# Two attention head loops: zero products taken out, the mask product moved behind the scores

## The chip, the cores and the metric

The kernel is one program on all 8 cores of a Trainium2 chip. Two cores share one sequence of the batch, and the cores exchange nothing while they run. Each core has five engines that run their own instruction streams and meet at semaphores: PE (TensorE, matrix products into PSUM), DVE (VectorE), ACT (ScalarE), POOL (GpSimd) and SP (which issues the DMAs). PE loads a stationary operand (LDWEIGHTS, listed as PEld) and then streams a moving operand against it (MATMUL). The time of an execution is the device time of the slowest core, in microseconds (us).

## The reference

The reference runs a stream of shape (4, 256, 256) through four attention layers and four feed-forward layers, with a normalisation at each boundary. The change touches the two causal attentions with 16 heads of width 16: the first attention of the program (called rope here, since it turns queries and keys) and the last (called bias). Both compute, per head, for every query row i and key row j

```
scores = q @ k.T * 16**-0.5
scores[j > i] = -inf
probs = softmax(scores)          # max subtracted, divided by the row's sum
out   = probs @ v
```

In the rope layer a core computes all 256 query rows; in the bias layer it computes 128 of them, its own half.

## The kernel before, in words

`program` runs eight layers one after the other, each in a block of its own with a boundary (normalisation and transposes) ahead of it. Layer 0 is `causal_attention(..., "rope", True, ...)` and layer 6 is `causal_attention(..., "bias", False, ...)`: the same function with two shapes. The order on every engine is the order in which the code issues; no scheduler moves it. Loads of a layer's weights are issued at its boundary, so nothing outside a layer is tied to a fixed time.

After the projections (and, in rope, the rotation) keys stand transposed in `kT` and queries in `qT`, both in an fp32 form of PE. Then comes the head loop, the only part that the change touches. Per head it is a pipeline over three engines:

- PE, `score(h)`: the scores of head h into one of three PSUM banks. The rope layer has `spans` of query tiles: tile 0 against the first 128 keys (columns 0 to 127), tile 1 against all 256 keys (columns 128 to 383), so W = 384 columns. The bias layer has one span, W = 256. The causal mask (0 or -1e30, bf16) is added by a product of the bf16 unit matrix `identb` with `mask`. In rope the mask's columns are a triangle, a block of zeros and a triangle again (`causal_mask`).
- DVE, `maxima(h)`: waits for `scores_ready` and reduces each span to the negated row maxima.
- ACT: exponentials of the span with the maxima as bias and the row sums on the side, then `probs_ready`.
- PE: transposes of the probabilities, W / 128 of them (L863).
- DVE: copies the transposed probabilities from PSUM to SBUF (L988).
- PE, `weigh(h)`: products with the values, 16 columns each (L846); every one appears in the trace as two loads and two products, since the operands are fp32.

In iteration h PE issues the scores of head h + 2, then one product with an all-zero operand (`keep_busy`, L97, 128 x 512, result unused), then waits for the probabilities of head h and transposes them, then weighs head h - 1 after a wait for DVE's copy. DVE reduces head h + 2 and copies head h. ACT takes heads in turn, two buffers deep.

Of the kernel before, what the change touches and what calls it, by code (L numbers as in the profile page):

```python
# [27 lines left out]
P = 128  # L28
# [5 lines left out]
NH, HD = 16, 16  # L34
# [663 lines left out]
def causal_attention(core, tag, rope, opening):  # L698
# [10 lines left out]
    KCH = NKV if rope else CH  # L709
    RQ, RK = 32, 128  # L710
    NQ = TPB if rope else 1

    spans = ((0, 0, 1), (1, P, 2)) if rope else ((0, 0, 2),)
    W = sum(n for _, _, n in spans) * P
    with Stage(core, tag) as st:
        if rope:
# [20 lines left out]
        mask = st.sb("mask", [P, W], BF16)  # L737
# [6 lines left out]
        qT = st.sb("qT", [P, CH, NQ * P], F32R)  # L744
        kT = [st.sb(f"kT{e}", [P, KCH, S], F32R) for e in range(2)]
# [7 lines left out]
        SB, TB, OB, YB, XB = 0, 3, 5, 6, 7  # L753
# [8 lines left out]
        ps = st.ps([P, 8, BANK])  # L762
# [18 lines left out]
        def _(pe):  # L781
# [20 lines left out]
            if rope:  # L802
                for k in range(KC):
                    pe.matmul(ps[:, YB, S:2 * S], w_kva[:, k, :], core.xT[:, k, :], start=k == 0, stop=k == KC - 1)
                for k in range(KC):
                    last = pe.matmul(ps[0:RQ, YB, 0:S], w_qa[:, k, :], core.xT[:, k, :], start=k == 0, stop=k == KC - 1)
# [3 lines left out]
                for t in range(TPB):  # L810
                    last = pe.matmul(tiles(YB, 2 * NKV * HD)[:, t, :], kva[:, t * P:(t + 1) * P], w_kvb[:],
                                     start=True, stop=True)
                last.then_inc(k_ready, 1)
                for t in range(TPB):
                    last = pe.matmul(tiles(XB, D)[:, t, :], qa[:, t * P:(t + 1) * P], w_qb[:], start=True, stop=True)
# [15 lines left out]
            def score(h):  # L831

                bank = SB + h % 3
                pe.matmul(ps[:, bank, 0:W], core.identb[:], mask[:], start=True, stop=False)
                for i, (t, c, n) in enumerate(spans):
                    last = pe.matmul(ps[:, bank, c:c + n * P], qT[:, h // 2, t * P:(t + 1) * P],
                                     kT[h % 2][:, h * KCH // NH, 0:n * P],
                                     start=False, stop=i == len(spans) - 1)
                last.then_inc(scores_ready, 1)

            def weigh(h):
                pe.wait_ge(pt_sb, h + 1)
                kv, pT = h * NKV // NH, probsT[:, h % 2, :]
                for t, c, n in spans:
                    for m in range(n):
                        last = pe.matmul(ps[:, OB, t * D + h * HD:t * D + (h + 1) * HD], pT[:, c + m * P:c + (m + 1) * P],  # L846
                                         v[:, m, kv, :], start=m == 0, stop=m == n - 1)
                return last
# [3 lines left out]
            pe.wait_ge(kT_odd, 1)  # L852
            pe.wait_ge(qT_sb, 1)
            score(0)
            score(1)
            pe.wait_ge(qT_sb, 2)
            for h in range(NH):
                if h + 2 < NH:
                    score(h + 2)
                core.keep_busy(pe, ps[:, YB, :], 1)  # L860
                pe.wait_ge(probs_ready, h + 1)
                for m in range(W // P):
                    last = pe.transpose(ps[:, TB + h % 2, m * P:(m + 1) * P], probs[:, h % 2, m * P:(m + 1) * P],  # L863
                                        core.ident[:])
                last.then_inc(pt_ready, 1)
                if h:
                    weigh(h - 1)
            weigh(NH - 1).then_inc(o_ready, 1)
            pe.wait_ge(o_sb, 1)
            for k in range(KC):  # L870
                for t in range(NQ):
                    last = pe.transpose(ps[:, XB, (k * NQ + t) * P:(k * NQ + t + 1) * P], o[:, t, k * P:(k + 1) * P],
                                        core.ident[:])
            last.then_inc(ot_ready, 1)
            pe.wait_ge(ot_sb, 1)
            for t in range(NQ):
                for k in range(KC):
                    pe.matmul(tiles(YB, D)[:, t, :], oT[:, k, t * P:(t + 1) * P], w_out[:, k, :], start=k == 0, stop=False)
                last = pe.matmul(tiles(YB, D)[:, t, :], ones[:], biases[:, len(bias_names) - 1, :], start=False, stop=True)
# [1404 lines left out]
```

## Time and profile before

| | us |
|---|---|
| three runs | 879.18, 942.49, 873.33 |
| their median | 879.18 |
| profiled execution, its own time | 874.23 |
| its span on the slowest core (core 4) | 872.3 |
| spans of the eight cores | 862.4 to 872.3 |
| PE busy, share of the span | 779.1, 89% |
| weight loads busy, share | 656.6, 75% |
| DVE busy, share | 547.8, 63% |
| ACT busy, share | 381.2, 44% |

The span is the time from the first to the last instruction of the slowest core; the execution's own time also holds what lies around it, 1.9 us here. Busy shares are averages over eight layers with different limits, so the share of an engine says little about one loop. The trace names an instruction by line, engine and operation, and gives its start, its duration and the idle time of its engine before it with what ended that idle time. Products are pipelined on PE: a record's duration contains the way through the array, so the pace of PE is read from start to start and not from durations. The granted clock is given as a share of full speed: 1.00 is 2.4 GHz and 0.50 is 1.2 GHz.

### The profile page before, as it was taken

To read this page: it belongs to the slowest core of one execution; us is meant where nothing else is said; L and a number is where in the kernel's file an instruction comes from. 1 tells how busy PE (TensorE), PEld (TensorE's weight loads), DVE (VectorE), ACT (ScalarE), POOL (GpSimd) and SP (SyncE) were. 2 spreads that over 40 slices of the span, in tenths; PEclk is the share of its full clock that TensorE was granted. 3 is DMA by queue.
4 is the path that set the end of the run, shared out by engine and by line. 5 is a ranking of instruction groups with operands and counts; after the bars stand their busy time and mean duration, and the time that the engine had idled before them with its cause. 6 is when DMAs were issued, how large, how long until landed. Compare 5 with 4: busy or idle time off the path is not lost. (4 is left out here: it accounts for less than half of the span.)

```text
span 872.3 us, 18547 instructions; the slowest of 8 cores (862.4 to 872.3 us)
## 1 busy us (share of the span) xinstructions
PE 779.1 (89%) x7533; PEld 656.6 (75%) x7562; DVE 547.8 (63%) x1249; ACT 381.2 (44%) x850; POOL 118.0 (14%) x100
## 2 busy tenths in 40 slices
PE   7888998789999999999999995787989999889597
PEld 3766995468888888888888884553469999647386
DVE  2646996967476767575757643365368888656143
ACT  2524662244454545454545431332147666344132
POOL 1000001541322222222222000000000000010000
PEclk9978998997999999999999998889979999999699
DMA  1006652111010101010100000320146666200773
GB/s 46 2 1 163 168 136 50 53 55 57 2 57 20 57 20 56 20 57 20 57 20 2 21 2 19 109 60 0 31 145 182 183 182 185 83 1 1 194 194 85
DMA packets 54414, 60.93 MB, mean 70 GB/s; under 512 B 8389, under 2 KB 43834, under 8 KB 54202
## 3 DMA queue, kind: packets, MB, share of 16 engines
q1 hardware_dynamic: 54330, 59.75, 24.0%
q8 instruction: 60, 0.98, 0.5%
q14 instruction: 24, 0.20, 0.1%
HBM read 59.61 MB, written 0.13 MB: 68 GB/s over the span
## 5 line engine op out<-in xcount | busy, mean ns | idle before, releaser
L97 PE MATMUL psum<-blank 128*128 128x512 bf16 x386 | 113.3, 433 | 19.1 <-PEq L102 7.4
L97 PEld LDWEIGHTS psum<-blank 128*128 128x128 bf16 x408 | 42.2, 109 | 72.0 <-issue 38.0
L1823 ACT COPY dh_Z<-psum 128x256 f32<-128x256 f32 x96 | 35.1, 373 | 114.2 <-PE psum L1614 111.6
L1966 DVE SCALAR_TENSOR_TENSOR dh_conv<-psum,dh_w,dh_conv 128x255 f32<-128x255 f32 (+2 forms) x144 | 59.9, 471 | 25.5 <-ACT dh_conv L1785 24.9
L272 POOL TENSOR_TENSOR b_rstd<-b_ve,minus_half 128x2 f32<-128x2 f32 (+1 forms) x18 | 12.6, 698 | 433.1 <-DVE b_ve L222 431.3
L478 PE MATMUL psum<-m_x_h,m_w_h 128*128 128x256 f32 x308 | 64.7, 293 | 1.4 <-DVE m_w_l L563 1.4
L478 PE MATMUL psum<-m_x_l,m_w_h 128*128 128x256 f32 x308 | 63.8, 290 | 0.0
L478 PE MATMUL psum<-m_x_h,m_w_l 128*128 128x256 f32 x308 | 63.4, 288 | 0.0
L547 ACT ACTIVATE m_silu<-psum 128x256 f32<-128x256 f32 (+1 forms) x104 | 36.9, 355 | 60.5 <-PE psum L478 60.3
L2024 DVE COPY_PREDICATED dh_ZT<-dh_masks,psum 128x256 f32<-128x256 int32 x96 | 43.1, 489 | 24.0 <-PE psum L1648 22.5
L1614 PE MATMUL psum<-ident,dh_ZT 128*128 128x128 f32 x384 | 52.4, 281 | 3.7 <-DVE dh_ZT L2024 3.5
L1638 PEld LDWEIGHTS psum<-dh_Z,dh_AT 64*64 64x64 f32 (+1 forms) x1408 | 46.0, 131 | 10.5 <-ACT dh_Z L1823 8.1
L1648 PE MATMUL psum<-dh_ZT,dh_X 64*64 64x32 f32 (+2 forms) x1408 | 51.5, 217 | 1.2 <-ACT dh_X L1831 1.1
L1648 PEld LDWEIGHTS psum<-dh_ZT,dh_X 64*64 64x64 f32 (+1 forms) x1408 | 45.9, 131 | 8.5 <-issue 3.1
L1638 PE MATMUL psum<-dh_Z,dh_AT 64*64 64x32 f32 (+2 forms) x1408 | 51.6, 217 | 0.6
L478 PEld LDWEIGHTS psum<-m_x_h,m_w_h 128*128 128x128 f32 x308 | 49.6, 198 | 2.5 <-DVE m_x_l L631 1.2
L478 PEld LDWEIGHTS psum<-m_x_l,m_w_h 128*128 128x128 f32 x308 | 49.9, 199 | 0.0
L478 PEld LDWEIGHTS psum<-m_x_h,m_w_l 128*128 128x128 f32 x308 | 49.6, 198 | 0.0
L1614 PEld LDWEIGHTS psum<-ident,dh_ZT 128*128 128x128 f32 x384 | 44.3, 146 | 5.3 <-DVE dh_ZT L2024 5.1
L496 PE MATMUL psum<-m_w_h 128*128 128x256 f32 (+1 forms) x170 | 44.8, 294 | 2.0 <-DVE m_w_l L649 1.7
L496 PE MATMUL psum<-m_w_l,m_w_h 128*128 128x256 f32 (+1 forms) x170 | 43.7, 282 | 0.0
L496 PE MATMUL psum<-m_w_h,m_w_l 128*128 128x256 f32 (+1 forms) x170 | 43.6, 282 | 0.0
(411 smaller groups left out, 1802.2 us busy)
## 6 DMA issues: line engine op xcount, KB each, us to landing
m_w<-in_ffn SPq DMA_DIRECT2D x50, 384.0 KB, 3.4
m_w_all<-in_ffn SPq DMA_DIRECT2D x50, 256.0 KB, 4.7
dh_w<-in_w_head SPq DMA_DIRECT2D x8, 780.0 KB, 4.6
m_w_down<-in_ffn SPq DMA_DIRECT2D x38, 128.0 KB, 4.0
dh_w_gate<-in_w_gatehead SPq DMA_DIRECT2D x8, 384.0 KB, 5.3
dh_w_out<-in_w_ohead SPq DMA_DIRECT2D x8, 384.0 KB, 3.1
df_w<-in_ffn SPq DMA_DIRECT2D x6, 384.0 KB, 6.6
m_w_down<-in_ffn SPq DMA_DIRECT2D x32, 64.0 KB, 3.3
```

Of the source, the lines that this page charges most:

```text
L97: pe.matmul(bank, self.blank[:, 0:P], self.blank[:], start=True, stop=True)
L272: pool.tensor_tensor(rstd[:], ve[:], core.minus_half[:, 0:nt], ALU.pow).then_inc(pow_out, 1)
L478: last = pe.matmul(gu[:, j % GUS, g, :], a[:, g * KC + k], b[:, k, :], start=n == 0 and k == 0, stop=n == len(products) - 1 and k == KC - 1)
L496: last = pe.matmul(acc[:, g % ACCS, n, :], a[lo:hi, n * P:(n + 1) * P], b[lo:hi, :], start=g in starts.get(j, []) and n == 0 and m == 0, s ...
L547: act.activation(silu[:, j % 3, :], gu[:, j % GUS, 0, :], ACT.Silu).then_inc(silu_ready, 1)
L1614: last = pe.transpose(tile_of(L, n, P), ZT[g % 3][:, n, :], core.ident[:])
L1638: last = pe.matmul(halves(q)[od, n % GH, packed_ev], AT[g % 3][ev, n, od], Z[ev, n, packed_ev], start=True, stop=True)
L1648: last = pe.matmul(halves(q)[ev, n % GH, packed_ev], X[od, n, ev], pairs(zt, LEVELS[lv], 1)[:, 0] if ev == od else zt[:, 0], start=True, s ...
L1823: act.copy(packed(Z[:, q * GH:(q + 1) * GH, :], m), pairs(L[:, q, :].rearrange("p (n c) -> p n c", n=GH), m, 0)).then_inc(s["z_ready"], 1)
L1966: last = dve.scalar_tensor_tensor(out, src, tap_of(m, c, TAPS - 1 - back), out, ALU.mult, ALU.add)
L2024: dve.copy_predicated(pairs(ZT[g % 3][:, q * GH:(q + 1) * GH, :], m, 1), packed(mask_of(1 + lv, GH), m), packed(halves(q), m)).then_inc(s[ ...
```

## The change

Three things change, all on PE, in the head loop of `causal_attention`.

1. The `keep_busy` product of each iteration is gone, in both layers: 16 per layer.
2. In `score`, the score products come first (the first of them opens the accumulation of the bank) and the mask product comes last and closes it. The semaphore `scores_ready` is raised by the mask product instead of the last score product.
3. In the rope layer the mask product covers only the two diagonal blocks: columns 0 to 127 and 256 to 383, as one product with a 2 x 128 pattern. The block of zeros between them is left out. In the bias layer the mask keeps its 256 columns.

```diff
             def score(h):
 
                 bank = SB + h % 3
-                pe.matmul(ps[:, bank, 0:W], core.identb[:], mask[:], start=True, stop=False)
                 for i, (t, c, n) in enumerate(spans):
-                    last = pe.matmul(ps[:, bank, c:c + n * P], qT[:, h // 2, t * P:(t + 1) * P],
-                                     kT[h % 2][:, h * KCH // NH, 0:n * P],
-                                     start=False, stop=i == len(spans) - 1)
-                last.then_inc(scores_ready, 1)
+                    pe.matmul(ps[:, bank, c:c + n * P], qT[:, h // 2, t * P:(t + 1) * P],
+                              kT[h % 2][:, h * KCH // NH, 0:n * P], start=i == 0, stop=False)
+                if rope:
+                    diagonal = lambda ap: ap.rearrange("p (b c) -> p b c", c=P)[:, 0:3:2, :]
+                    pe.matmul(diagonal(ps[:, bank, 0:W]), core.identb[:], diagonal(mask[:]), start=False,
+                              stop=True).then_inc(scores_ready, 1)
+                else:
+                    pe.matmul(ps[:, bank, 0:W], core.identb[:], mask[:], start=False, stop=True).then_inc(scores_ready, 1)
...
             for h in range(NH):
                 if h + 2 < NH:
                     score(h + 2)
-                core.keep_busy(pe, ps[:, YB, :], 1)
                 pe.wait_ge(probs_ready, h + 1)
```

The order of PE's products around one steady head of the rope loop, before (weigh, scores, zero product, transposes, weigh):

```order
L846 MATMUL psum<-rope_v,rope_probsT 128x16 x3
L834 MATMUL psum<-rope_mask,identb 128x384
L836 MATMUL psum<-rope_kT,rope_qT 128x128
L836 MATMUL psum<-rope_kT,rope_qT 128x256
L97 MATMUL psum<-blank 128x512
L863 MATMUL psum<-ident,rope_probs 128x128 x3
L846 MATMUL psum<-rope_v,rope_probsT 128x16 x3
```

and now:

```order
L849 MATMUL psum<-rope_v,rope_probsT 128x16 x3
L835 MATMUL psum<-rope_kT,rope_qT 128x128
L835 MATMUL psum<-rope_kT,rope_qT 128x256
L839 MATMUL psum<-rope_mask,identb 128x2x128
L865 MATMUL psum<-ident,rope_probs 128x128 x3
L849 MATMUL psum<-rope_v,rope_probsT 128x16 x3
```

Behind the weighing now stands a score product with an fp32 stationary operand, and ahead of the transposes the mask product with its bf16 one.

The same place of the bias loop on PE, before:

```order
L846 MATMUL psum<-bias_v,bias_probsT 128x16 x2
L834 MATMUL psum<-bias_mask,identb 128x256
L836 MATMUL psum<-bias_kT,bias_qT 128x256
L97 MATMUL psum<-blank 128x512
L863 MATMUL psum<-ident,bias_probs 128x128 x2
```

and now:

```order
L849 MATMUL psum<-bias_v,bias_probsT 128x16 x2
L835 MATMUL psum<-bias_kT,bias_qT 128x256
L842 MATMUL psum<-bias_mask,identb 128x256
L865 MATMUL psum<-ident,bias_probs 128x128 x2
```

Mask and score have changed places, and the zero product is gone. The other engines issue what they issued, in the same order.

## Rows read from the trace of the kernel before

**Rows 1.** Head of the page: span and the cores' spans.

```profile
span 872.3 us, 18547 instructions; the slowest of 8 cores (862.4 to 872.3 us)
```

**Rows 2.** Busy by stretch (PE, PEld, DVE, ACT, POOL), then clock, DMA share, GB/s.

```profile
27.90:53.80 25.90, 24.91 (x204) 23.00 (x208) 17.74 (x48) 15.36 (x65) 0.00 (x0) 1.00 0.01 2
...
786.00:789.40 3.40, 3.37 (x15) 2.73 (x16) 1.56 (x5) 1.56 (x6) 0.00 (x0) 0.50 0.00 0
789.40:804.00 14.60, 14.26 (x122) 12.82 (x122) 10.79 (x27) 6.78 (x24) 0.00 (x0) 1.00 0.00 1
300.00:400.00 100.00, 96.90 (x1392) 89.50 (x1395) 69.17 (x157) 52.44 (x113) 28.58 (x17) 1.00 0.11 34
```

**Rows 3.** Timeline, rope loop, a steady head: start, duration, instruction, idle before.

```profile
38.20 0.32 PE L834 MATMUL psum<-rope_mask,identb 128*128 128x384 bf16 x1
...
38.59 0.39 PE L97 MATMUL psum<-blank 128*128 128x512 bf16 x1
...
38.78 0.62 DVE L979 TENSOR_REDUCE rope_neg_max<-psum 128x1 f32<-128x128 f32 x2 [0.42 <-PE psum L836]
38.81 0.49 PE L863 MATMUL psum<-ident,rope_probs 128*128 128x128 f32 x3
39.03 0.75 PEld L846 LDWEIGHTS psum<-rope_v,rope_probsT 128*128 128x128 f32 x6
39.14 0.74 PE L846 MATMUL psum<-rope_v,rope_probsT 128*128 128x16 f32 x6
39.34 0.56 DVE L988 COPY rope_probsT<-psum 128x384 f32<-128x384 f32 x1
...
39.73 0.32 PE L834 MATMUL psum<-rope_mask,identb 128*128 128x384 bf16 x1
```

**Rows 4.** Timeline, bias loop, a steady head.

```profile
797.27 0.27 PE L834 MATMUL psum<-bias_mask,identb 128*128 128x256 bf16 x1
...
797.50 0.39 PE L97 MATMUL psum<-blank 128*128 128x512 bf16 x1
...
797.69 0.42 DVE L979 TENSOR_REDUCE bias_neg_max<-psum 128x1 f32<-128x256 f32 x1 [0.17 <-PE psum L836]
797.72 0.38 PE L863 MATMUL psum<-ident,bias_probs 128*128 128x128 f32 x2
...
797.94 0.52 PE L846 MATMUL psum<-bias_v,bias_probsT 128*128 128x16 f32 x4
...
798.31 0.27 PE L834 MATMUL psum<-bias_mask,identb 128*128 128x256 bf16 x1
```

**Rows 5.** Instructions of L846: count, then minimum, median, maximum in ns.

```profile
L846 PEld LDWEIGHTS psum<-rope_v,rope_probsT x96: 186/192/193, 31.4 to 53.5; 128*128 128x128 f32 x96
```

**Rows 6.** Timeline, start of the rope loop: the first transposes.

```profile
30.13 0.55 PE L863 MATMUL psum<-ident,rope_probs 128*128 128x128 f32 x3 [0.66 <-ACT rope_probs L906]
```

**Rows 7.** Timeline, end of the rope loop: loads of the last weighing.

```profile
52.97 0.74 PEld L846 LDWEIGHTS psum<-rope_v,rope_probsT 128*128 128x128 f32 x6 [0.17 <-DVE rope_probsT L988]
```

**Rows 8.** Timeline, bias loop: the first reduces, the last copy and weighing.

```profile
784.95 1.09 DVE L979 TENSOR_REDUCE bias_neg_max<-psum 128x1 f32<-128x256 f32 x3 [3.09 <-PE psum L836]
...
802.86 0.42 DVE L988 COPY bias_probsT<-psum 128x256 f32<-128x256 f32 x1 [0.38 <-PE psum L863]
803.34 0.52 PEld L846 LDWEIGHTS psum<-bias_v,bias_probsT 128*128 128x128 f32 x4 [0.26 <-DVE bias_probsT L988]
```

**Rows 9.** Timeline, start of the bias loop: the first mask, and two later ones.

```profile
784.52 0.27 PE L834 MATMUL psum<-bias_mask,identb 128*128 128x256 bf16 x1 [1.52 <-issue]
...
786.51 0.42 PE L834 MATMUL psum<-bias_mask,identb 128*128 128x256 bf16 x1
...
788.53 0.37 PE L834 MATMUL psum<-bias_mask,identb 128*128 128x256 bf16 x1
```

**Rows 10.** Busy by stretch, instructions of L97 alone (PE, PEld).

```profile
300.00:400.00 100.00, 0.00 (x0) 0.00 (x0) 1.00 0.11 34
```

**Rows 11.** Busy by stretch on core 0: its bias loop.

```profile
784.40:802.40 18.00, 17.48 (x144) 15.12 (x144) 13.23 (x32) 9.46 (x33) 0.00 (x0) 1.00 0.00 1
```

## The prediction

> **What bounds the kernel now.** I read the line of cores first. The profiled cores end between 862.4 and 872.3 us, and core 4 is the last [rows 1]; all rows are of core 4 unless a group says otherwise. The edit touches two head loops only, so I then asked for busy time by stretch [rows 2]. The rope loop lies at 27.90 to 53.80, the bias loop at 784.52 [rows 9] to 804.00: together 45.4 of 872.3 us, about 5%. Nothing outside them can change except by moving earlier.
>
> In the rope loop PE is busy 24.91 of 25.90 us, weight loads 23.00, DVE 17.74, ACT 15.36 [rows 2]. The timeline of one steady head [rows 3] shows why. A mask product starts at 38.20 and the next one at 39.73: 1.53 us a head. PE has no wait between them; the DVE reduce of this head idles 0.42 us for PE, so PE sets the pace. The pieces, start to start: mask and two score products 0.39 (38.20 to 38.59), zero product 0.22 (to 38.81), three transposes 0.33 (to 39.14), weighing until the next mask 0.59. The bias loop reads alike [rows 4]: 797.27 to 798.31, 1.04 a head, made of mask and score 0.23, zero product 0.22, transposes 0.22, weighing 0.37.
>
> One more thing has to be seen: the weight loads pace the short products. Six loads of the weighing take 0.75 us from the first's start to the last's end [rows 3] and one lasts 0.19 [rows 5], so they follow each other every (0.75 - 0.19)/5 = 0.11 us, though each product has only 16 columns. Transposes also go one per 0.11 (0.33/3). The weighing of 0.59 is five such steps and 0.03 to 0.04 more: the mask's own bf16 load adds almost nothing there, and the fp32 load of the first score runs under the mask product. The order of products therefore matters, not only their columns.
>
> **The change part by part.** Times in us per head, steady heads.
>
> *Zero product out:* -0.22 in both loops. It hid the transposes' first load (0.11). What covers that load now is the mask product, which stands last: a 256-column mask takes half of the 0.23 that equal mask and score columns take in bias [rows 4], 0.115, just enough.
>
> *Rope mask over two blocks:* 384 columns become 256. At 0.115 for 256, 384 cost 0.17, so -0.055. The hole between the blocks is new; no row shows a product with one. Below, it costs nothing; above, I let the product double, +0.115. I take nothing: columns are what the rows' durations follow. The Trainium skill (Advanced Engine Details and Errata, PSUM Cachelines) says that a non-contiguous pattern slows matmuls significantly, and that two consecutive elements should be contiguous; runs of 128 satisfy the second half, and by the first the doubled value would be the likelier, which leaves 2.4 of the gain below instead of 3.8. No run shown has such a product.
>
> *Score opens, mask closes:* what follows the last weighing load is now an fp32 load instead of the mask's, and nothing runs above it: 0.11 in place of 0.03, so +0.08 in both loops. Bounds: 0, if it is fetched earlier than I think, and 0.11. I take 0.08, since fp32 load follows fp32 load at 0.11 in the weighing itself. The mask's load comes under the 256-column score and is short. DVE's wait moves from the last score to the mask, at the same distance from the start of the group in bias (the same two products in the other order).
>
> Steady sum: rope -0.22 - 0.055 + 0.08 = -0.195 (1.53 to about 1.34); bias -0.22 + 0.08 = -0.14 (1.04 to 0.90).
>
> *How many heads.* There are 16 heads per loop, with one mask each; the first three groups are issued before any transposed head. The 13 that follow make 12 steady intervals: rope 12 x 0.195 = 2.3, bias 12 x 0.14 = 1.7. At the start nothing is won: the first transposes idle 0.66 us for the first exponential [rows 6], and without the zero product they idle longer. I charge 0.1 per loop, as the wrap load and the copies of the first heads come later against PE. At the end two heads lose the zero product and gain a load (-0.14 each), but the last weighing already waits 0.17 for DVE's copy [rows 7], so I count 0.1 per loop. Rope 2.3, bias 1.7, minus nothing net: 4.0.
>
> *Who is late next.* Rope: DVE has 0.62 + 0.56 = 1.18 of work against 1.34. Bias: 0.42 + 0.42 = 0.84 [rows 4, 8] against 0.90, and the weighing of a head waits for DVE's copy. Counted from the start of a score group, DVE's reduce begins at 0.42 (797.27 to 797.69), the copy after it at 0.84, ends at 1.26, and PE may load 0.06 later (copy from 802.86 for 0.42, load at 803.34 [rows 8]): 1.32. PE wants that load at 0.90 + 0.12 + 0.11 + 0.11 = 1.24 (score, mask, one transpose of the next head). So it would be 0.08 late, unless DVE's instructions overlap: three reduces took 1.09, not 1.27 [rows 8], 0.09 less per pair, and then it is on time. I take half of that price: each late load shifts about half of its size per head, 0.04, half of it 0.02, so 12 x 0.02 = 0.2 off. The forecast gain is **3.8 us** (rope 2.3, bias 1.5).
>
> **Which time it is taken from.** The profiled execution took 874.23 us; 874.23 - 3.8 = **870.4**. The three runs shown had 873.33, 879.18 and 942.49: their median of 879.18 lies 5 above the profiled execution and the lowest 0.9 below, so two ordinary runs of one kernel lie further apart than this gain.
>
> **The rivals.**
>
> *Slower: the clock falls in the loops* (4%). The zero products are PE activity, and they go. In the bias loop of core 4 the granted clock was 0.50, the 1.2 GHz level, from 786.00 to 789.40 [rows 2], after PE had idled 1.52 us ahead of the first mask [rows 9]. There a mask followed a mask after 2.02 us (786.51 to 788.53 [rows 9]) instead of 1.04. If both loops ran so throughout, PE's steady heads would last 2.68 and 1.80: +1.15 x 12 and +0.76 x 12, 23 us, and some 4 in the other heads: 874.2 + 27 = 901, 3% slower. It passes 2% once about two thirds of the heads run at that level. Against it: at 300 to 400 us the clock is 1.00 with no zero product at all (count 0 [rows 10]) and PE busy 96.90 of 100 [rows 2], and in the loops PE stays busy with loads and products. The Trainium skill (TensorE: Matmul & The Clock Gate, What's actually happening) puts the throttled level as the default that activity releases, so it speaks against removing filler work where PE waits; the trace agrees at 786, not at 300.
>
> *One short fall more at a loop's start* (14%). The first heads wait for DVE and ACT, now without filler. The price is the difference between core 4's bias loop, 19.5 us (784.52 to 804.00), and core 0's, which kept 1.00 for 18.00 [rows 2, 9, 11]: 1.5 us. One more in the slowest core's path leaves a gain of 2.3: 871.9; two leave 0.8: 873.4.
>
> *DVE's copy takes over in bias, or the masked blocks' hole costs* (15%). The late load in full costs another 0.3 to 0.5; the doubled mask product 12 x 0.115 = 1.4. The gain is then 2 to 3.4: about 871.6.
>
> *The score's load is hidden after all* (5%). Then 0.08 x 24 = 1.9 more: 868.5.
>
> *It does nothing* (2%), because PE's pieces were slack after all: 874.2. The DVE waits in [rows 3] speak against it.
>
> **How the numbers follow.** The forecast, PE pacing both loops at 1.34 and about 0.92, has 60%. Its own range, with the ordinary spread of runs (873.3 to 879.2 before, less 3.8), is 869 to 876. The hidden load lowers the bottom to 867; the short falls and the copy raise the top to 878. So **866.5 to 878.5**. A measurement of this kernel tells about 2%, 17.5 us, from no change. No case gains that much (1% for what I do not see); slower by that needs the clock rival (4%); within 2% has 95%.
>
> **What would show it.** Right: mask to mask in steady rope heads 1.32 to 1.36, in bias 0.89 to 0.95; no record of the zero product between scores and transposes; the rope loop from first score to last weighing shorter by about 2.3 us, bias on a core that keeps 1.00 by about 1.5; DVE's idle ahead of its reduce nearly gone in bias; the first score's load right behind the last weighing load and its product 0.11 later. Wrong: a granted clock of 0.50 inside either loop after its first heads; a wait of the weighing for the copy in each bias head; a rope mask product followed by its transposes at 0.2 instead of 0.11; or stages outside the loops that change by more than their usual microsecond or two.

## The result and the profile after

The changed kernel took 892.59 us (median of six runs; 890.8 to 895.03), the kernel before 877.41 (median of six; 873.33 to 942.49). A seventh run of the change, outside that median, took 886.59. The ratio is 1.018, with an interval of 1.013 to 1.023: slower, and the interval doesn't say whether by more or by less than 2%. Medians here are of all runs, while ratios leave out the runs in which a whole die shows a lower clock or the time is over 1.5% above the kernel's fastest. The time lies 14 us above the top of the predicted range.

The profiled execution took 890.80 us; the head of its page:

```profile
span 888.8 us, 18512 instructions; the slowest of 8 cores (859.8 to 888.8 us)
```

In it cores 4 to 7 also show stretches at a clock of 0.81 outside the two loops, so the spans read below are those of cores 0 to 3:

```profile
core: us from the first to the last instruction, mean granted TensorE clock
core 0: 863.3 us, clock 0.948
core 1: 876.4 us, clock 0.940
core 2: 859.8 us, clock 0.950
core 3: 879.8 us, clock 0.934
```

Before, the eight cores ended between 862.4 and 872.3 [rows 1]. Now cores 0 and 2 stand at the lower end of that or below it, and cores 1 and 3 above its upper end. The stretches of both loops tell the two kinds apart. Busy time by stretch, core 0 after (columns as in [rows 2]: PE, PEld, DVE, ACT, POOL, then clock, DMA share, GB/s):

```profile
27.90:51.60 23.70, 22.77 (x192) 21.29 (x192) 17.43 (x49) 15.41 (x66) 0.00 (x0) 1.00 0.01 2
779.80:796.30 16.50, 15.62 (x128) 14.17 (x128) 12.14 (x33) 9.48 (x33) 0.00 (x0) 1.00 0.00 1
```

The same for core 1, around its bias loop:

```profile
779.30:781.20 1.90, 1.34 (x9) 1.04 (x9) 1.09 (x3) 1.43 (x5) 0.00 (x0) 1.00 0.00 0
781.20:784.60 3.40, 3.40 (x19) 3.18 (x17) 2.13 (x5) 1.77 (x8) 0.00 (x0) 0.50 0.00 0
784.60:807.00 22.40, 22.36 (x105) 21.22 (x104) 10.20 (x24) 6.27 (x23) 0.00 (x0) 0.50 0.00 1
807.00:818.70 11.70, 9.77 (x22) 4.00 (x23) 3.36 (x11) 0.74 (x2) 1.15 (x2) 0.50 0.29 62
```

And core 1 before, around the same loop:

```profile
785.30:787.10 1.80, 1.47 (x9) 0.99 (x10) 1.09 (x3) 1.43 (x5) 0.00 (x0) 0.99 0.00 0
787.10:790.50 3.40, 3.40 (x18) 2.77 (x16) 1.70 (x4) 1.27 (x6) 0.00 (x0) 0.50 0.00 0
790.50:804.90 14.40, 14.14 (x122) 12.56 (x121) 10.68 (x26) 6.78 (x24) 0.00 (x0) 1.00 0.00 1
```

This is the whole result in three fences. Where the clock keeps 1.00, the loops are shorter by what was forecast: the rope loop, from its first score or mask to its last weighing, is 23.55 us on every core (25.93 before), the bias loop 16.40 on core 0 (17.97 on the cores of before that kept 1.00). But on cores 1, 3, 5 and 6 the clock falls to 0.50 between 1.2 and 1.9 us after the start of the bias loop and stays there to its end and some 11 us beyond. (Behind the loop the other cores are at 0.50 for a while too, core 2 from 793.6 to 803.8, so it is inside the loop that the fall costs.) Their bias loops last 27.66 to 27.90 us. Before, it fell at the same place on cores 1, 2 and 4, and came back after 3.4 us, so that it cost 1.5 (19.5 against 17.97). The fall isn't new. What is new is that it doesn't end.

The sum closes to 2 us, each core against itself before. Core 3 had no fall before: 871.2 less the 3.95 saved in the two loops, plus 27.9 - 16.4 = 11.5 for the fallen one, is 878.8; it has 879.8. Core 1 fell in both: 870.9 less 2.38 in rope, plus 27.7 - 19.5 in bias, is 876.7; it has 876.4. Core 0 fell in neither: 869.1 - 3.95 = 865.2; it has 863.3.

The steady heads by themselves, rope loop after, core 0 (start, duration, instruction, idle before):

```profile
40.27 0.48 PE L835 MATMUL psum<-rope_kT,rope_qT 128*128 128x128 f32 x2
...
40.59 0.28 PE L839 MATMUL psum<-rope_mask,identb 128*128 128x256 bf16 x1
...
40.71 0.49 PE L865 MATMUL psum<-ident,rope_probs 128*128 128x128 f32 x3
40.91 0.62 DVE L981 TENSOR_REDUCE rope_neg_max<-psum 128x1 f32<-128x128 f32 x2 [0.27 <-PE psum L839]
...
41.04 0.74 PE L849 MATMUL psum<-rope_v,rope_probsT 128*128 128x16 f32 x6
...
41.62 0.48 PE L835 MATMUL psum<-rope_kT,rope_qT 128*128 128x128 f32 x2
```

Score to score 1.35 (1.53 in [rows 3]). The mask with the hole is followed by its transposes after 0.12, against 0.11 for the mask without one below, so the hole costs next to nothing. From the first weighing product to the next score it is 0.58, where [rows 3] had 0.59 up to a mask: that stretch hasn't grown, though the prediction put the exposed load there. The bias loop after, core 0:

```profile
788.29 0.19 PEld L835 LDWEIGHTS psum<-bias_kT,bias_qT 128*128 128x128 f32 x1
788.32 0.36 PE L835 MATMUL psum<-bias_kT,bias_qT 128*128 128x256 f32 x1
...
788.53 0.28 PE L842 MATMUL psum<-bias_mask,identb 128*128 128x256 bf16 x1
...
788.64 0.38 PE L865 MATMUL psum<-ident,bias_probs 128*128 128x128 f32 x2
...
788.85 0.42 DVE L981 TENSOR_REDUCE bias_neg_max<-psum 128x1 f32<-128x256 f32 x1 [0.15 <-PE psum L842]
788.86 0.52 PE L849 MATMUL psum<-bias_v,bias_probsT 128*128 128x16 f32 x4
...
789.23 0.36 PE L835 MATMUL psum<-bias_kT,bias_qT 128*128 128x256 f32 x1
```

0.91 a head (1.04 in [rows 4]), no wait on PE for DVE's copy, and DVE still idles 0.15. The place of the extra time is the score group: score to mask 0.21 and mask to transposes 0.11, together 0.32, where mask and score together had 0.23 in [rows 4]. The score's product starts 0.03 behind its load. On core 1, whose clock fell, the start of the loop and two later heads read:

```profile
779.34 0.36 PE L835 MATMUL psum<-bias_kT,bias_qT 128*128 128x256 f32 x1 [1.52 <-issue]
...
780.93 0.45 PE L865 MATMUL psum<-ident,bias_probs 128*128 128x128 f32 x2 [0.52 <-ACT bias_probs L908]
...
782.77 0.56 PE L835 MATMUL psum<-bias_kT,bias_qT 128*128 128x256 f32 x1
...
784.50 0.56 PE L835 MATMUL psum<-bias_kT,bias_qT 128*128 128x256 f32 x1
```

PE idled 1.52 us ahead of the first score and 0.52 ahead of the first transposes; then the clock fell, and every head lasts 1.73 us with no idle time on PE at all.

### The profile page after: what moved, and what is told of

Same layout as the page of the kernel before. It is cut to its first block and busy times, and to the rows that moved or that the text cites. A ratio compares the mean times of both kernels' runs of the same rounds, so it can differ in the third digit from the quotient of the medians.

```text
span 888.8 us, 18512 instructions; the slowest of 8 cores (859.8 to 888.8 us)
## 1 busy us (share of the span) xinstructions
PE 810.4 (91%) x7530; PEld 679.5 (76%) x7530; DVE 549.2 (62%) x1249; ACT 382.2 (43%) x850; POOL 118.1 (13%) x100
## 3 DMA queue, kind: packets, MB, share of 16 engines
q1 hardware_dynamic: 54330, 59.75, 22.9%
## 5 line engine op out<-in xcount | busy, mean ns | idle before, releaser
L97 PE MATMUL psum<-blank 128*128 128x512 bf16 x376 | 112.0, 451 | 16.2 <-PEq L120 6.5
L97 PEld LDWEIGHTS psum<-blank 128*128 128x128 bf16 x376 | 39.5, 111 | 74.4 <-issue 51.9
L478 PE MATMUL psum<-m_x_h,m_w_h 128*128 128x256 f32 x308 | 66.5, 300 | 1.4 <-DVE m_w_l L563 1.4
L478 PE MATMUL psum<-m_x_l,m_w_h 128*128 128x256 f32 x308 | 65.6, 297 | 0.0
L478 PE MATMUL psum<-m_x_h,m_w_l 128*128 128x256 f32 x308 | 65.3, 296 | 0.0
L478 PEld LDWEIGHTS psum<-m_x_h,m_w_h 128*128 128x128 f32 x308 | 51.7, 207 | 2.6 <-DVE m_x_l L631 1.2
L478 PEld LDWEIGHTS psum<-m_x_l,m_w_h 128*128 128x128 f32 x308 | 52.0, 208 | 0.0
L478 PEld LDWEIGHTS psum<-m_x_h,m_w_l 128*128 128x128 f32 x308 | 51.9, 208 | 0.0
```

The source lines that it names most:

```text
L97: pe.matmul(bank, self.blank[:, 0:P], self.blank[:], start=True, stop=True)
L478: last = pe.matmul(gu[:, j % GUS, g, :], a[:, g * KC + k], b[:, k, :], start=n == 0 and k == 0, stop=n == len(products) - 1 and k == KC - 1)
```

## Experiments

Three zero products already stand ahead of each loop (`keep_busy(..., 3)` in the printed code); I call them the fill ahead. In what follows a loop "falls" when its clock goes to 0.50 in the first heads, and "sticks" when it stays there to the end. Loop times are from the first score or mask to the last weighing.

### Which part of the change: zero product or order

`zero_out_only` is the kernel before with one line less.

```diff
-                core.keep_busy(pe, ps[:, YB, :], 1)
```

> The kernel before with nothing but the zero product of each head taken out of both head loops; mask first, whole mask, as before. Theory A (the zero products bring the clock back after a fall; without them a loop keeps the level at which it starts): on cores whose clock falls at the start of the bias loop it stays at 0.50 to the loop's end, their bias loop takes 25 us or more against about 16 on the others, and the slowest core is near 888. Rival B (the new order, with the mask last and an fp32 load behind the weighing, keeps the clock low): falls end after one stretch of 3.4 us as in the kernel before, no bias loop exceeds 18.5 us, program about 870. Steady heads at full clock by the load pacing: rope 1.31, bias 0.82 to 0.85.

One run: 879.43 us, with the kernel before at 876.81 (twelve of its thirteen runs between 871.79 and 880.92). A single time decides nothing at that spread; the loops in the trace do. Bias loops of core 0 and of core 2:

```profile
772.80:796.70 23.90, 23.71 (x122) 23.48 (x122) 12.51 (x30) 8.49 (x32) 0.00 (x0) 0.50 0.00 1
...
780.50:796.05 15.55, 14.77 (x128) 13.48 (x128) 12.10 (x32) 9.47 (x33) 0.00 (x0) 1.00 0.01 1
```

Four cores fell and stuck (25.0 to 25.3 us), four kept 1.00 (15.56). So taking the zero product out is enough for the bias falls to stick. No rope loop fell in this trace. The steady heads are also shorter than those of the full change, 1.307 and on average 0.849 (0.81 and 0.89 by turns) against 1.353 and 0.909: without zero products the new order costs 0.05 to 0.06 a head.

`order_only` is the changed kernel with the zero product put back.

```diff
+                core.keep_busy(pe, ps[:, YB, :], 1)
                 pe.wait_ge(probs_ready, h + 1)
```

> The changed kernel with the zero product put back into every head of both loops; scores first, mask last over two blocks, as changed. Theory A: falls at the start of the bias loop end after one stretch of 3.4 us, bias loops of 19 to 21 us at most, program 874 to 880. Theory B: fallen bias loops stay at 0.50 to the end, over 30 us with the zero product in, program near 895. Steady heads at full clock: rope 1.53 - 0.055 + 0.08 = 1.56, bias 1.04 + 0.08 = 1.12 if the fp32 load behind the weighing is exposed, unchanged if it is hidden.

One run: 879.8 us. Five bias loops fell, and each came back after one stretch of 3.4 us, as on core 0:

```profile
778.90:782.40 3.50, 3.50 (x16) 2.80 (x16) 1.70 (x4) 1.37 (x6) 0.00 (x0) 0.51 0.00 0
782.40:797.70 15.30, 15.03 (x121) 13.46 (x121) 10.62 (x25) 6.79 (x24) 0.00 (x0) 1.00 0.00 1
```

Heads last 1.570 and 1.125: the order with its smaller mask costs 0.03 in rope and 0.085 in bias, and doesn't make a bias fall stick.

### Does the zero product bring the bias loop back, and when

`zero_in_bias`: the changed kernel with the zero product in the bias loop only (`if not rope:` ahead of the line above).

> The changed kernel with the zero product put back in the bias loop alone. Theory A: rope loop 23.5 us as changed; bias falls return after 3.4 us; bias head 1.12; program 872 to 876, ratio to the kernel before 0.995 to 1.002. Theory B: fallen bias loops stay low, ratio 1.015 or more. Rival C (the falls have become more frequent or longer by something outside the bias loop, as a die's lower clock): ratio 1.01 or more whatever the bias loop holds.

887.86 us, ratio 1.011 (1.004 to 1.019): the expected 872 to 876 was missed. The bias loops did as expected (19.08; one fell and came back, 20.61). But the rope loop fell on cores 2 and 5, and stuck. Core 2, its rope loop:

```profile
26.00:28.60 2.60, 1.92 (x14) 1.42 (x14) 1.68 (x6) 2.25 (x8) 0.00 (x0) 1.00 0.00 0
28.60:66.90 38.30, 38.29 (x181) 36.96 (x179) 17.02 (x42) 12.96 (x58) 0.00 (x0) 0.50 0.00 1
```

41.08 us in place of 23.55, 2.59 a head: a second place of loss, 17.5 us, that the first trace of the change hadn't shown. It isn't due to the bias loop, which comes 700 us later; so the changed kernel was profiled again.

> The changed kernel once more, for a second profile of it. By what the eight runs so far show, cores that fall at the start of the bias loop keep 0.50 to its end (27.7 to 27.9 us against 16.4), and some cores may fall at the start of the rope loop and keep 0.50 there (41 us against 23.5), which the first profile of it did not show but three kernels with its rope loop did (2, 3 and 3 of 8 cores). Program 885 to 897.

`after_again` took 900.65 us. The rope loop fell on cores 1, 2, 6 and 7 (41.2 to 41.5 us), the bias loop on 3, 4, 6 and 7. Spans of some of its cores, and then the busy time of core 6 in the fallen part of its two loops:

```profile
core 3: 876.9 us, clock 0.935
...
core 5: 861.4 us, clock 0.951
core 6: 898.8 us, clock 0.903
core 7: 890.0 us, clock 0.919
```

```profile
28.20:67.30 39.10, 39.09 (x183) 37.75 (x183) 17.01 (x42) 13.42 (x60) 0.00 (x0) 0.50 0.00 1
803.00:829.60 26.60, 26.25 (x122) 24.90 (x122) 12.66 (x31) 8.65 (x32) 0.00 (x0) 0.50 0.00 1
```

A core that falls in neither loop ends at 861 to 865, one that falls in one at 874 to 884, one that falls in both at 890 to 899. The two prices on top of the first, 861.4 to 865.2 + 17.95 + 11.5, make 891 to 895. Of the six runs above, the five that were not profiled have a slowest core of 890.5 to 893.2 and a fastest one at 859 to 870 in the same run. That is the level of a core that fell in both; this is argued from the spans, since only two executions of the change have a trace.

Which zero products matter, then, was tried in three pieces of the bias loop, by the condition ahead of that line:

```diff
+                if not rope and 4 <= h < 8:      # zero_mid
+                if h < 4:                        # zero_early, both loops
+                if not rope and h >= 4:          # zero_late
                     core.keep_busy(pe, ps[:, YB, :], 1)
```

> The changed kernel with the zero product put back for heads 4 to 7 of the bias loop only. Theory A (the zero products' work brings a fallen clock back; once back, the loop holds it without them): cores whose clock falls at the bias loop's start go back to 1.00 within or right after heads 4 to 7, then keep 1.00 through heads 8 to 15; their bias loop takes 20 to 24 us instead of 27.9, the others 17.3 (16.4 + 4 x 0.22). Rival D (the loop without zero products cannot hold full clock for long either, or the level of the start holds to the end of the loop whatever runs): fallen cores at 0.50 to the end, 29 to 30 us, or they fall again after head 8.

895.69 us (two runs). Bias fell on five cores and stuck on all (29.4 us): the expected return didn't come. Rope fell on the three others.

> The changed kernel with one zero product in heads 0 to 3 of both loops, none later. Theory A2 (what the zero products are good for lies in the first heads: they keep a wait at the start from becoming a fall, and in bias they bring the clock back in the first stretch; later ones only cost time): no rope loop over 25 us, bias falls end after one stretch (loops 16.9 to 19), program 869 to 874, ratio 0.993 to 0.999. Rival F (a return needs the zero product in every head, as in the kernel before): fallen bias loops stay low, 28 us, program near 887. Rival G (the rope falls have nothing to do with the zero products): some rope loops of 41 us.

880.45 us, ratio 1.002 (0.998 to 1.006). Bias fell on two cores and stuck (28.8, 29.2), so the expected return failed here too. But no rope loop fell. The two bias falls hold a warning. Those of `order_only` ended 5.2 to 5.3 us after the loop's start, and up to there the two kernels issue the same instructions in this loop, with three zero products: the next one starts at 5.9 there, and at 6.25 and 6.65 on the fallen cores here. Yet five of five ended then, and neither of these two. So whether a fall ends after its first stretch isn't settled by the code alone, and two falls are few.

> The changed kernel with the zero product in heads 4 to 15 of the bias loop, none before and none in rope. Theory A3 (a fallen bias loop comes back only under zero products kept up over several heads; four were too few): fallen cores go back to 1.00 somewhere in heads 4 to 15, at most about 10 us after head 4 as the longest fall in the kernel before without fill (10.2 us), loops 20 to 26 us. Theory A4 (only the dense first heads bring it back; zero products in steady heads do nothing): fallen cores stay at 0.50 to the end, loops over 32 us.

896.83 us (two runs). Rope fell on two cores. Bias fell on two cores as well. On core 5 it stuck, on core 7 it came back after 13.6 us, so neither theory holds for both:

```profile
795.90:826.50 30.60, 30.60 (x133) 26.29 (x131) 12.31 (x29) 7.97 (x29) 0.00 (x0) 0.50 0.00 1
...
778.90:792.50 13.60, 13.47 (x58) 11.75 (x59) 6.08 (x15) 4.51 (x17) 0.00 (x0) 0.50 0.01 1
792.50:802.10 9.60, 9.44 (x78) 8.42 (x76) 6.37 (x15) 3.98 (x14) 0.00 (x0) 1.00 0.00 0
```

With one zero product in every head from the first, every bias fall traced ended; with zero products in some heads only (the three above and `head0_only` below), one of ten did.

### Does it bring the rope loop back

`before_no_fill` is the kernel before without the fill ahead, so that loops with all their zero products fall more often.

```diff
-            core.keep_busy(pe, ps[:, YB, :], 3)
```

> The kernel before without the 3 zero products that stand ahead of each head loop, where PE waits for the copies of queries and keys; the zero product of each head stays. Theory A: PE idles longer ahead of the loops, so more cores fall at the start of either loop (5 of 8 or more in bias, some in rope, where none fell), but each fall ends after one stretch of 3.4 us and costs 1.5 to 1.7 us: bias loops at most 19.6, rope loops at most 27.7, program 874 to 880. Rival: a fall in the rope loop stays low to its end (rope loop over 40 us), zero product or not, since no fall was seen there in the kernel before.

897.31 us (two runs). Core 2, its rope loop from the fall on, and its bias loop:

```profile
28.30:73.20 44.90, 43.90 (x195) 40.31 (x198) 17.32 (x43) 13.79 (x62) 0.00 (x0) 0.50 0.00 1
803.10:809.90 6.80, 6.56 (x32) 5.74 (x32) 3.23 (x8) 2.25 (x8) 0.00 (x0) 0.50 0.00 0
809.90:822.10 12.20, 11.90 (x102) 10.71 (x103) 8.91 (x21) 5.64 (x20) 0.00 (x0) 1.00 0.00 1
```

Here the rival held for rope. On two cores the rope loop stuck, 46.88 us, though each head had its zero product. Bias fell on seven cores and came back on all, after 3.4, 6.8 or 10.2 us. So "the zero product ends a fall" is true of the bias loop only. In rope what protected the kernel before was that its loop didn't fall: none did in its trace, nor in that of `order_only`.

> The kernel before without fill ahead of the loops, as in before_no_fill, but with two zero products per head instead of one in both loops. Theory A3 (the return is a matter of how much PE streams per head): rope falls, which stayed to the loop's end with one product, now end inside the loop, so that no rope loop exceeds 36 us (29.4 = 25.9 + 16 x 0.22 without a fall), and bias falls end after 3.4 us. If rope falls last whatever is streamed: rope loops of 53 us on the cores that fall.

`two_zeros` (the line above with a 2, no fill ahead) took 900.75 us (median of three runs, 883.7 to 907.03). In its trace no rope loop fell, so whether more zero products would bring rope back wasn't put to the test. Bias fell on five cores and came back after 3.4 or 6.8 us.

### Taking the idle time ahead of the loop away

```diff
-            core.keep_busy(pe, ps[:, YB, :], 3)
+            core.keep_busy(pe, ps[:, YB, :], 3 if rope else 10)   # fill_ahead
+            core.keep_busy(pe, ps[:, YB, :], 7 if rope else 10)   # ahead_only, after_filled, mask_first_filled
...
+                if h == 0:                                         # head0_only: 1; the two filled: 3; both loops
+                    core.keep_busy(pe, ps[:, YB, :], 3)
```

> The changed kernel with 10 zero products instead of 3 ahead of the bias loop, where PE waits 1.5 us for ACT's copies of the keys; none in the loops. Theory A with the idle ahead of the loop as the fall's cause: no core falls at the start, all bias loops 16.4 us, program 866 to 872, ratio 0.990 to 0.996, better than both kernels. If the first heads' own waits (0.5 us and more for the first exponential) cause the fall: some cores still fall and stay, slowest near 889, ratio 1.015. Theory B or C: as the latter.

882.22 us, the median of ten runs, with the kernel before at 876.81; the ratio, 0.999 (0.993 to 1.004), rests on three of the ten and says little. The bias loop fell on none of the eight cores, 16.40 on all: its loss is gone with not one zero product in the loop. Rope, whose fill was left as it was, fell on three cores, and with that the expected 866 to 872 was missed.

> The changed kernel with one zero product in head 0 of both loops and none later; the waits ahead of the loops as before. If head 0 is what guards the rope start: no rope loop over 25 us. In bias falls still occur (PE idles 1.5 us ahead, as before) and stay low, since heads 1 to 3 have no zero product: loops of 28 us, program 882 to 892. If heads 1 to 3 matter for the guard too: rope loops of 41 us on some cores.

One run: 875.42 us, below the expected 882 to 892. No rope loop fell; bias fell on one core and stuck (27.85), as expected.

> The changed kernel with 7 (rope) and 10 (bias) zero products ahead of the loops, and none inside them, not in head 0 either. If the idle time ahead of the loop is the fall's cause in both: no core falls, rope 23.5, bias 16.4 us, program 868 to 873. If in rope the wait inside head 0 (0.64 to 0.83 us for the first exponential) is the cause: rope loops of 41 us on some cores, bias none.

One run: 870.6 us, the cores between 858.6 and 868.7. No loop fell: rope 23.54 to 23.76, bias 16.40. PE at both starts on core 0, with no idle time ahead of the first scores:

```profile
28.61 0.47 PE L835 MATMUL psum<-rope_kT,rope_qT 128*128 128x128 f32 x2
...
30.87 0.55 PE L865 MATMUL psum<-ident,rope_probs 128*128 128x128 f32 x3 [0.64 <-ACT rope_probs L908]
...
778.02 2.32 PE L97 MATMUL psum<-blank 128*128 128x512 bf16 x10
...
781.95 0.44 PE L865 MATMUL psum<-ident,bias_probs 128*128 128x128 f32 x2 [0.52 <-ACT bias_probs L908]
```

The waits of 0.64 and 0.52 for the first exponential are still there and did no harm in this execution. What had gone is the idle time ahead of the loops (1.52 in bias, 0.66 in rope).

> The changed kernel with PE's waits at the two starts filled: 7 (rope) and 10 (bias) zero products ahead of the loop instead of 3, and 3 in head 0; none in the other heads. Theory A: no core falls in either loop; rope loops 23.5, bias loops 16.4 us on all cores; program 868 to 872, ratio 0.991 to 0.997: the gain of 3.8 us that was forecast for the change, and somewhat more since the kernel before pays its own falls in bias. Rival E (falls in the loops come from the loop's thin work and not from the waits at its start): some loops still take 28 (bias) or 41 us (rope), ratio 1.00 to 1.02.

872.7 us, ratio 0.996 (0.993 to 0.999), that is 1 to 6 us less than the kernel before at 877.12: the forecast gain of 3.8 lies inside. No loop fell to 0.50 in its first heads; the bias loops of cores 6 and 7 ran at 0.81 for 10 us and took 17.8 to 17.9.

> The kernel before with the zero products taken out of heads 1 to 15, its old order (whole mask first, scores after), and the two starts filled as in after_filled. Theory A with the load pacing: no falls; rope head 1.31 and bias head 0.85, loops 22.9 and 15.6 us, so 0.6 + 0.8 us less than after_filled; program 866 to 871, ratio 0.989 to 0.996, the fastest of all kernels here. If the order of mask and scores cost nothing: equal to after_filled. Rival E: as there.

870.64 us, ratio 0.995 (0.992 to 0.998): the old order (mask first, all 384 columns) with the same fill. Its median is the lowest of the kernels run more than once. The interval overlaps that of `after_filled`, but the loops in its trace are shorter on every core, as expected: 22.9 to 23.0 against 23.5 in rope, 15.55 against 16.4 in bias. Core 0 of it, both loops:

```profile
28.30:51.30 23.00, 22.86 (x197) 21.50 (x195) 17.38 (x48) 15.36 (x65) 0.00 (x0) 1.00 0.01 1
784.30:799.85 15.55, 15.31 (x132) 13.69 (x131) 12.09 (x32) 9.45 (x33) 0.00 (x0) 1.00 0.00 1
```

## Why the prediction was wrong

**What held: the sum of the steady loops.** Forecast 2.3 us in rope and 1.5 in bias; measured, on cores that keep 1.00, 25.93 - 23.55 = 2.38 and 17.97 - 16.40 = 1.57. By terms: the order was put at +0.08 in bias, +0.025 net of the smaller mask in rope, and measured +0.085 and +0.03 (`order_only` against the kernel before). The zero product was put at 0.22 a head and measured 0.22 in both loops in the new order (`order_only` against the change); in the old order it is 0.23 in rope and 0.19 in bias (`zero_out_only`), so the two parts don't simply add up.

That the agreement is so close is in part luck. The 0.2 us taken off in bias for a late copy answers to nothing in the trace, while the bias head won 0.13 instead of 0.14; and in rope 12 heads at 0.18 make 2.2, so the rest came from the first and last heads, which had been counted as nothing net. The price of the order was right, its place was not: the stretch behind the weighing is as long as before, and the group of score and mask grew. That an exposed fp32 load is the reason stays argued. The mask with the hole cost at most 0.01. Here the Trainium skill (Advanced Engine Details and Errata, PSUM Cachelines), by whose first rule the product would have been slower, was not borne out: 0.12 from mask to transposes with the hole, 0.11 without (788.53 to 788.64). `ahead_only` at 870.6 and `after_filled` at 872.7 are close to the 870.4 of the forecast: the sum is a whole kernel's time as soon as the loops don't fall.

**The step that failed: the price of a fall.** The rival "one short fall more at a loop's start" (14%) took 1.5 us from [rows 2, 9, 11], as the difference between two bias loops of the kernel before. That row was read as the cost of a fall. It was the cost of a fall that something ended after 3.4 us, and the change removes what it took: with a zero product in every head the three bias falls of the kernel before and all thirteen traced in `order_only`, `zero_in_bias` and `before_no_fill` ended within 3.4 to 10.2 us; without any, all twelve in `zero_out_only`, the changed kernel and `after_again` lasted to the loop's end. So no fall more was needed, four of eight cores instead of three: the falls that were there became longer. The term measured 11.3 to 11.5 us in bias. In rope, where the prediction saw no fall, it measured 17.5 to 18.0.

**The rival that came nearest had the right heads and the wrong condition.** "The clock falls in the loops" priced the heads at 1.80 and 2.68 us; they lasted 1.73 and 2.59. It asked for both loops at 0.50 for two thirds of the heads, with a chance of 4%, and its 901 us for both loops throughout is about what `after_again` took (900.65, with two cores that fell in both). In fact each core falls or not by itself, and the slowest of eight sets the time: four of eight cores fell in bias in each of the two traces of the change, none and four in rope. One core that falls is enough to lose the gain.

**The evidence against it proved another thing.** The stretch at 300 to 400 us, at 1.00 with no zero product [rows 2, 10], shows a busy PE that keeps the full level. It doesn't show one that regains it. Both loops of the change keep 1.00 when they start there (core 0: 1.00 throughout), and both keep 0.50 when they fall (core 1: PE busy 22.36 of 22.40 us). The Trainium skill (TensorE: Matmul & The Clock Gate, What's actually happening) says that the throttled level is the default and activity releases it. Weighed against the row at 786, this was the warning to follow. The traces add that the changed loop, with PE busy for those 22.36 of 22.40 us, didn't release it.

**The forecast's own signs.** Of those named as wrong, "a granted clock of 0.50 inside either loop after its first heads" is what the trace shows on four cores. A wait for the copy in each bias head and a slow mask product in rope didn't appear, and outside the loops the sums above leave up to 2 us. Of those named as right, the heads came out (1.35 and 0.91) and so did the loops on cores that keep 1.00, but two didn't: DVE's idle time ahead of its reduce in bias was to be nearly gone and is 0.15 (0.17 before), and the first score's product was to start 0.11 behind its load and starts 0.03 behind it.

**What stays open.** Why the bias loop regains the level with a zero product in every head, once with zero products from head 4 on, and in none of seven falls with four of them early or in the middle; whether anything in the rope loop could; and what decides on which cores a loop falls. The cores run the same instructions, and in the two traces of the change it was cores 1, 3, 5 and 6 and then 3, 4, 6 and 7 that fell in bias.

Rope fell in 14 of the 48 loops traced that have the new order, no zero product in head 0 and three ahead. It fell in none of 32 with three ahead and a zero product in head 0 (the kernel before, `order_only`, `zero_early`, `head0_only`), in none of 24 with seven ahead, and in 2 of 16 with the fill gone (`before_no_fill`, `two_zeros`). It also fell in none of the eight of `zero_out_only`, which has the old order and no zero product, so whether the new order has a part in rope's falls isn't shown. Without the zero product the first transposes idle 0.65 us instead of 0.42, which would fit, but `ahead_only` idles as long there and didn't fall. (The 0.66 in [rows 6] is no counterexample: on that core the trace lacks the product record of head 0's zero product and has its load alone, at 29.31.)

## What to carry to other kernels

Before filler work is removed, read what the engine's level is around it, and ask two questions: does the loop hold the level, and does it get it back after a fall? A row of a fall that ended prices only falls that end, and if the removed work may have ended it, the bound is the whole loop at the lower level on the slowest core. Here filler was best put where PE waits, ahead of the loop. With 7 and 10 products there no loop fell to 0.50 in its first heads in three traces (`ahead_only`, `after_filled`, `mask_first_filled`), and they took no time on the path: from the start of the queries' transposes to the first score it is 3.24 us in rope with three of them, on core 0 of the change, and with seven, on core 0 of `ahead_only`; in bias 3.21 with three and 3.20 with ten. The 16 inside cost 0.2 us each. And the order of products is a term of its own: in these loops the mask belongs first, by 0.05 to 0.06 us a head.

## What the runs showed of the hardware

- PE's level stayed at 0.50 through 44.9 us in which PE was busy 43.90 and streamed a 512-column product every 2.9 us (`before_no_fill`, core 2), while the same loop kept 1.00 on six other cores of that execution.
- With an idle time of 1.52 us ahead of the bias loop and short waits in its first heads, 31 of 80 traced bias loops fell. With the idle time ahead filled none did, in traces of `fill_ahead`, `ahead_only`, `after_filled` and `mask_first_filled` (32 loops; in two of them the clock was 0.81 for 10 us).
- A moving operand of two runs of 128 columns with a gap between took as long as one of 256 columns in a row, within 0.01 us (0.12 and 0.11 us to the next product).
